# First cross attention of a decoder: the value product in four pieces of three key blocks instead of six of two

**Trace summary.** How to read it: one execution, slowest core, us unless ns; L and a number is a source line. 1 busy time by engine, 2 the same in 40 slices (tenths; PEclk the granted TensorE clock), 3 DMA queues, 4 the chain that set the end, 5 groups by cost and what they waited for, 6 DMA issues and landing times. The chain is left out here.

```text
span 3225.0 us, 71968 instructions
## 1 busy us (share of the span) xinstructions
PE 2574.0 (80%) x28905; PEld 1748.4 (54%) x28905; DVE 1570.8 (49%) x3098; ACT 1291.2 (40%) x1956; POOL 651.0 (20%) x778
## 2 busy tenths in 40 slices
PE   5856999999936999997559917758999999992391
PEld 3534666666624666665437705545666666662381
DVE  4665888888832222222514446543444444456102
ACT  3424777777722333331102203333555555550120
POOL 1314444444400101010363321210000000000102
PEclk9976999999968999998679959979999999996596
DMA  1017777777741000000423230001111100100341
GB/s 41 1 23 179 201 200 200 200 200 201 181 136 81 1 0 0 0 0 6 139 78 102 91 109 1 1 20 60 41 41 41 41 27 35 41 2 6 105 172 42
DMA packets 85904, 245.75 MB, mean 76 GB/s; under 512 B 17599, under 2 KB 35316, under 8 KB 80724
## 3 DMA queue, kind: packets, MB, share of 16 engines
q1 hardware_dynamic: 75397, 225.00, 24.1%
q0 software_dynamic: 9264, 17.78, 1.7%
q10 hardware_dynamic: 1050, 0.19, 0.0%
HBM read 146.37 MB, written 30.26 MB: 55 GB/s over the span
## 5 line engine op out<-in xcount | busy, mean ns | idle before, releaser
L1183 DVE TENSOR_REDUCE xa_mx<-xa_SB 100x1 f32<-100x482 f32 (+1 forms) x768 | 487.3, 656 | 106.6 <-PE xa_SB L997 72.2
L1948 ACT ACTIVATE xa_Pb<-xa_ST 128x800 f32<-128x800 f32 x384 | 300.7, 835 | 301.7 <-PE xa_ST L1881 301.7
L1134 ACT ACTIVATE xa_Pb<-xa_ST 128x600 f32<-128x600 f32 x512 | 335.6, 670 | 128.7 <-PE xa_ST L1029 94.4
L997 PE MATMUL xa_SB<-xa_KS,xa_QS 96*100 96x482 bf16 (+1 forms) x768 | 299.3, 391 | 3.5 <-DMA xa_KS<-xa_kp 1.9
L1974 DVE TENSOR_TENSOR xa_V<-xa_PV,xa1k_bv 128x256 f32<-128x256 f32 x192 | 81.4, 424 | 344.5 <-PE xa_PV L1865 344.5
L1025 PE MATMUL xa_ST<-xa_QS,xa_KS 99*128 99x100 bf16 x3072 | 237.2, 210 | 1.5 <-ACT xa_QS L1126 0.7
L1984 DVE TENSOR_SCALAR xa_Pb<-xa_Pb,xa1k_hi 128x800 f32<-128x800 f32 x384 | 226.2, 629 | 11.6 <-ACT xa_Pb L1948 10.6
L1046 PE MATMUL xa_OB<-xa_Pb,xa_V 128*17 128x100 f32 x6144 | 207.1, 253 | 4.1 <-DMA xa_V<-in_ctxV 3.8
L1865 PE MATMUL xa_PV<-xa1k_wv,xa_cx 128*128 128x256 f32 x768 | 207.9, 393 | 3.1 <-DVE xa_V L1974 3.1
L1025 PEld LDWEIGHTS xa_ST<-xa_QS,xa_KS 99*128 99x128 bf16 x3072 | 176.4, 99 | 48.7 <-issue 19.3
L2165 POOL DMA_INDIRECT s_in<-all_X,ff1w_slot x16 | 16.0, 998 | 886.1 <-PEq L2160 881.5
(11 more groups left out here) (391 smaller groups left out, 4536.5 us busy)
## 6 DMA issues: line engine op xcount, KB each, us to landing
xa_KS<-xa_kp SPq DMA_DIRECT2D x384, 192.0 KB, 3.5
xa_V<-in_ctxV SPq DMA_DIRECT2D x64, 408.0 KB, 5.2
xa_kf<-in_ctxT SPq DMA_DIRECT2D x32, 768.0 KB, 5.6
xa_cx<-in_ctxT SPq DMA_DIRECT2D x16, 1536.0 KB, 6.7
ff1w_w<-in_L1f_w SPq DMA_DIRECT2D x16, 1024.0 KB, 6.8
m_in<-in_k_pad_rows SPq DMA_DIRECT2D x1, 8385.0 KB, 29.4
moe_xr<-m_in SPq DMA_DIRECT2D x65, 129.0 KB, 2.1
moew_wgu<-in_L0m_wgu SPq DMA_DIRECT2D x1, 5632.0 KB
```

The lines of the kernel that those rows point to most:

```text
L997: last = pe.matmul(SB[0:T, k % 2, 0:hi - lo], QS[0:STK, q, j, :], KS[0:STK, q, j, lo:hi], start=True, stop=(part < 2), skip_group_check=True)
L1134: act.activation(Pb[:, half, j, :].rearrange("k (c t) -> k c t", c=2), ST[0:KB, k % 2, :, 0:3 * T], ACT.Exp, scale=HD ** -0.5).then_inc(S[ ...
L1183: dve.tensor_reduce(mx3[:, q % 2, j, part:part + 1], SB[0:T, k % 2, 0:CUTS[part + 1] - CUTS[part]], AX_X, ALU.max).then_inc(S["maxed"], 1)
L1948: act.activation(Pb[:, n % 2, :, i, :], ST[:, :, 2 * T * i:2 * T * (i + 1)], ACT.Exp, scale=HD ** -0.5).then_inc(exp_done, 1)
```

**Starting point.**

- median of three runs: 3231.05 us (3230.88 to 3239.47)
- profiled execution, its span: 3226.8 us, 3225.0 us
- value product, first and last start: 285.9 us, 914.3 us
- granted TensorE clock, 300 to 800 us: 1.00
- busy in 600 to 800 us: TensorE, VectorE, ScalarE, GpSimd: 194.2, 170.2, 146.4, 96.5 us

**Computes.**

```python
qh = q.reshape(B, Sq, HEADS, hd).transpose(0, 2, 1, 3)
kh = k.reshape(B, Sk, HEADS, hd).transpose(0, 2, 1, 3)
vh = v.reshape(B, Sk, HEADS, hd).transpose(0, 2, 1, 3)
scores = jnp.einsum('bhqd,bhkd->bhqk', qh, kh) / math.sqrt(hd)
qi = jnp.arange(Sq)[:, None] + (Sk - Sq)
ki = jnp.arange(Sk)[None, :]
scores = jnp.where(ki <= qi, scores, jnp.asarray(MASKED_BIAS, scores.dtype))
attn = jax.nn.softmax(scores, axis=-1)
out = jnp.einsum('bhqk,bhkd->bhqd', attn, vh)
```

**Patch.** Each half of the value product is cut into two pieces of three key blocks, placed behind the sets k = 1 and 3, and 5 and 7; nothing stands at k = 2 and 6. At k = 1 and 5 the longer piece lies, as before, between the two chunks of scores. The waits at k=5 and the signal behind the last piece of a half remain.

```diff
-                    for i in (2 * piece, 2 * piece + 1):
+                    for i in range(3 * piece, 3 * piece + 3):
                         kb = half * HKB + i
                         for j in range(4):
                             last = pe.matmul(OB[32 * j:32 * j + HD + 1, 0:T], V[:, q, kb, j, :],
                                              Pb[:, half, j, i * T:(i + 1) * T], start=(kb == 0),
                                              stop=(kb == NKB - 1), skip_group_check=True)
-                    if piece == 2:
+                    if piece == 1:
                         last.then_inc(S["pv_done"], 1)
...
                             for chunk in chunks[:1]:
                                 score_chunk(n + ahead, (q + ahead) % NQ, chunk)
-                            if 1 <= k < 4 and before:
-                                weigh(n - 1, (q - 1) % NQ, 1, k - 1)
-                            if k >= 5:
+                            if k in (1, 3) and before:
+                                weigh(n - 1, (q - 1) % NQ, 1, k // 2)
+                            if k in (5, 7):
                                 if k == 5:
                                     pe.wait_ge(v_in[q], 16 * (b + 1))
                                     if before:
                                         pe.wait_ge(S["ot_sb"], n)
-                                weigh(n, q, 0, k - 5)
+                                weigh(n, q, 0, k // 2 - 2)
...
-                for piece in range(3):
+                for piece in range(2):
                     weigh(STEPS - 1, 3, 1, piece)
```

**Effect.** The kernel needs nearly the same time, 0.5% more.

The kernel after takes 3250.34 us (median of nine runs, 3241.62 to 3256.64) against 3231.05 us for the kernel before in the same comparison (nine runs, 3225.6 to 3239.47). The ratio is 1.005, with a 95% interval of 1.0035 to 1.0065: slower by half a per cent, 19 us between the medians. The profiled execution took 3247.36 us, its span is 3245.6 us.

The account below looks back on a forecast made before the run. The prediction took each step as a relay between TensorE and VectorE, bound by whichever the other waits for. Terms of 0.16 + 0.16 + 0.12 = 0.44 us a step, 28 us over 64 steps, gave 3259 us, range 3234 to 3272.

Parts of the forecast that it names:

- terms at k=5 and k=7: First half of the value product: the longer piece delays turning at k=5 and the next step at k=7, 0.16 us each.
- term at k=1: Second half: the masked chunk behind the longer piece comes about 0.12 us late, and six VectorE reductions slip with it.
- The piece at k=3: Second half of the value product, behind set k=3: there is slack, so the longer piece adds nothing to the sum.
- The other way out: Whole step: TensorE's work binds, two switches of 0.16 us saved, 20 us, giving 3211 us; chance of faster 0.13.

**Why the prediction held, and where it failed.**

The kernel became slower, 3250.34 us against 3231.05, by a ratio of 1.005 (1.0035 to 1.0065). The prediction was 3259 us, 28 us slower; two of its three terms held and the third was nothing.

**The main cause.** The first half of the value product, cut into two long pieces, has each of them at a place where its length goes into the step. At k=5 the piece stands between two chunks of scores, and the second chunk, its reduction on VectorE, the addition of the output and the turning of the maxima follow one another. At k=7 it stands between that turning and the next step's set 0, where TensorE works without a listed wait. A piece of three key blocks holds TensorE 0.17 us longer than one of two (0.64 against 0.47 us), and the step grows by 0.17 us in the first place and 0.15 in the second, 0.32 of 9.94 us. Over 63 step distances that is 20 us; the value product, from first to last matmul, took 647.7 us instead of 628.4. In three kernels that kept the long pieces at k=1 and 3, the first half put back to three pieces of two blocks gave 3230.93 us, cut into two, one and three blocks, so that only the piece at k=7 is long, 3238.58, and into three, one and two, so that only the one at k=5 is long, 3243.58, beside 3230.32 us for the kernel before. What is taken away at k=6, 0.47 us, had filled TensorE's wait for VectorE: the kernel after has two idle times there, 0.18 and 0.31 us, so nothing comes back.

**The terms at k=5 and k=7 held.** They were put at 0.16 us each, from the spacing of 16 matmuls in one row of the trace; they measured 0.17 and 0.15. The reason given for the second, that the piece at k=7 follows a chunk which waited for VectorE, is not what the trace of the kernel before shows:

```profile
709.35 0.21 PE L1029 MATMUL xa_ST<-all_identb,xa_mask 100*128 100x100 bf16 x1
709.40 0.37 PE L997 MATMUL xa_SB<-xa_KS,xa_QS 96*100 96x480 bf16 x1
```

That chunk starts 0.05 us behind the last matmul of its set, and the reduction that frees its buffer had ended at 709.27. The term was paid because TensorE shows no idle time from the turning to set 0.

**The term at k=1 failed.** The prediction said that the masked chunk behind the piece at k=1 comes 0.12 us late, that six reductions in a row slip with it, and that the piece taken from k=2 returns nothing because VectorE sets the pace. The chunk did come late, by 0.16 us: its reduction starts 2.17 us after set 0 (708.02 - 705.85) where it started 2.01 us after it (702.34 - 700.33). But the six were not back to back. Their row gave 4.00 us for six, 0.667 from start to start, and the prediction took this for VectorE's own pace. The waits inside were too short for the row to list them. The timelines of TensorE and of VectorE in the kernel before, the second cut between the reductions, show one:

```profile
700.33 0.44 PE L1025 MATMUL xa_ST<-xa_QS,xa_KS 99*128 99x100 bf16 x6
...
703.35 0.41 PE L997 MATMUL xa_SB<-xa_KS,xa_QS 96*100 96x482 bf16 x1
```

```profile
702.34 1.31 DVE L1183 TENSOR_REDUCE xa_mx<-xa_SB 100x1 f32<-100x480 f32 x2
703.79 0.66 DVE L1183 TENSOR_REDUCE xa_mx<-xa_SB 100x1 f32<-100x482 f32 x1
...
705.05 0.17 DVE L1190 TENSOR_REDUCE xa_mx<-xa_mx 100x4 f32<-100x12 f32 x1
```

Two end at 703.65 and the next starts at 703.79: it waited for the chunk behind the piece at k=2, whose matmul ends at 703.76. With that piece gone, the late reduction and the three behind it run in 2.51 us (708.02 to 710.53) instead of 2.67 (702.34 to 705.01), and the step's maxima are reduced 4.72 us after set 0 in both kernels (705.05 - 700.33 and 710.57 - 705.85). So at k=2 the removed piece did return what the longer one at k=1 took, set 0 to set 5 stayed at 5.41 us, and the second half cost nothing: with its long pieces alone the kernel kept its time (ratio 0.9997, 0.9984 to 1.0011). Without this term the sum would have been 0.32 us a step, 20 us.

**The piece at k=3** was said to have slack, and has: it stands in the part of the step that did not change.

**The saving that did not come.** The other way out in the prediction was that TensorE's work binds and two switches between kinds of matmuls are saved in each step, 20 us. A piece of one, two and three blocks held the next matmul 0.30, 0.47 and 0.64 us, so 0.13 us a piece is fixed and 0.17 us goes with each block; the fixed part was put at 0.16 us. It was saved twice a step, but at k=6 TensorE now waits instead, and from set 0 to set 5, where the piece at k=2 is gone, the step kept its 5.41 us. The busy time of TensorE does not show the saving either: it fell from 194.2 to 188.3 us in 200, but over a step of 9.94 and 10.26 us that is 9.65 and 9.66 us. The Trainium skill, in TensorEngine Tiling (Array Packing), section Key Properties, says that changing the tiling mode drains TensorE, which would be a fixed cost for each piece; the 0.13 us fits that, and no run here separates it from other causes.

**What the busy share hid.** TensorE was busy 194.2 us in 200 before. With the second chunk moved ahead of the piece at k=5, and pieces as long as in the changed kernel, it was busy 195.3 us, and the kernel took 3219.92 us. The Trainium skill, in Trainium Kernel Development and Optimization, section Performance Expectations, calls matmul busy time a bad measure of how close a kernel is to its limit, because matmuls are pipelined; this trace agrees, since a kernel whose TensorE was 97% busy became 10 us faster with the same matmuls in another order.

**What to carry to other kernels.**

Before work is moved between the places of a fixed order, find for each place what the next instruction of the other engines waits for: work taken from a place that ends in a wait gives nothing back, and work added ahead of the instruction that releases a chain is paid in full. Where a piece must stand near such an instruction, put it behind; here that one move made 3219.92 us of 3250.34. A row that merges several instructions is no measure of an engine's pace: cut it and look at the starts.

**What was not expected of the hardware.**

Reductions whose input is ready start closer together than they are long. One takes 0.66 us in the records, but in the kernel after two take 1.23 us together, so the second starts 0.57 us after the first. In a chain of reductions VectorE therefore had about 0.09 us of room for each, which the length of a single one does not show.
